# Turned output rows and key dots land in the bank of the turned probabilities instead of the K banks

**Profile.** How to read it: one execution, slowest core, us unless ns; L and a number is a source line. 1 busy time by engine, 2 the same in 40 slices (tenths; PEclk the granted TensorE clock), 3 DMA queues, 4 the chain that set the end, 5 groups by cost and what they waited for, 6 DMA issues and landing times. The chain is left out here.

```text
span 852.1 us, 15692 instructions; the slowest of 8 cores (831.0 to 852.1 us)
## 1 busy us (share of the span) xinstructions
PE 756.8 (89%) x5635; PEld 713.8 (84%) x5635; DVE 590.9 (69%) x1099; ACT 471.0 (55%) x1008; POOL 433.2 (51%) x588
## 2 busy tenths in 40 slices
PE   2989999999999999998999999979587889999886
PEld 2979998899989989988898989977476788988865
DVE  2657677686676786876767677644466999888853
ACT  3667766766657667665575747633124445636420
POOL 4674575474572754745647374423104637666330
PEclk9899999999989999999898989998899989989988
DMA  5332243232323222122111213100035215332000
GB/s 142 101 81 68 55 85 67 53 84 53 89 42 93 70 67 67 46 60 57 43 50 43 62 42 48 21 13 2 0 125 174 100 50 173 100 125 75 1 1 12
DMA packets 43943, 56.21 MB, mean 66 GB/s; under 512 B 17430, under 2 KB 29402, under 8 KB 43868
## 3 DMA queue, kind: packets, MB, share of 16 engines
q1 hardware_dynamic: 43868, 55.22, 24.4%
HBM read 52.63 MB, written 0.33 MB: 62 GB/s over the span
## 5 line engine op out<-in xcount | busy, mean ns | idle before, releaser
L638 DVE SCALAR_TENSOR_TENSOR xa_kT<-xa_kbank,xa_bk,xa_kT 64x258 fp32r<-64x258 f32 x256 | 124.4, 486 | 62.4 <-ACT xa_kT L492 58.2
L897 PEld LDWEIGHTS xa_vbank<-xa_v,xa_probsT 128*128 128x128 f32 x1024 | 126.2, 201 | 18.0 <-issue 17.6
L897 PE MATMUL xa_vbank<-xa_v,xa_probsT 128*128 128x68 f32 x1024 | 131.1, 284 | 11.4 <-DVE xa_probsT L648 11.3
L356 POOL TENSOR_TENSOR xa_ctx_lo<-xa_ctx_ring,xa_ctx_hi 128x516 fp32r<-128x516 f32 x64 | 83.6, 1306 | 79.6 <-ACT xa_ctx_hi L476 79.6
L492 ACT ACTIVATE xa_kT<-xa_kbank,xa_bk 128x516 fp32r<-128x516 f32 x128 | 88.6, 693 | 57.6 <-PE xa_kbank L852 55.8
L505 ACT ACTIVATE xa_probs<-xa_score,xa_neg_max 128x257 f32<-128x257 f32 x256 | 101.1, 487 | 16.9 <-DVE xa_neg_max L644 16.7
L366 POOL TENSOR_TENSOR xa_q_heads_twice<-xa_wk,xa_head_masks 128x512 fp32r<-128x512 f32 x64 | 65.3, 1042 | 68.9 <-DVE xa_q_lo L633 68.9
L852 PE MATMUL xa_kbank<-xa_ctx_hi,xa_wk_hi 128*128 128x258 f32 x256 | 83.1, 324 | 4.3 <-DVE xa_kT L638 3.5
L644 DVE TENSOR_REDUCE xa_neg_max<-xa_score 128x2 f32<-128x514 f32 x128 | 82.3, 683 | 4.3 <-PE xa_score L879 4.3
L379 POOL TENSOR_TENSOR xa_last_part<-xa_v_last_rows,xa_probs 128x272 f32<-128x272 f32 x64 | 42.0, 656 | 78.2 <-issue 61.9
L886 PE MATMUL xa_ptrans<-ident,xa_probs 128*128 128x128 f32 x512 | 78.0, 275 | 0.7 <-ACT xa_probsT L509 0.7
(11 more groups left out here) (308 smaller groups left out, 2062.9 us busy)
## 6 DMA issues: line engine op xcount, KB each, us to landing
xa_ctx_ring<-in_ctxT SPq DMA_DIRECT2D x64, 258.0 KB, 3.0
xa_v_last_rows<-v_last_dram SPq DMA_DIRECT2D x64, 136.0 KB, 3.8
mo_wv_raw<-in_mo_wv SPq DMA_DIRECT2D x16, 512.0 KB, 4.2
mo_wo_raw<-in_mo_wo SPq DMA_DIRECT2D x16, 512.0 KB, 4.3
xa_o_raw<-xa_o_sum SPq DMA_DIRECT2D x256, 8.5 KB, 1.8
mo_wqk_raw<-in_mo_wqk SPq DMA_DIRECT2D x4, 512.0 KB, 5.1
mo_wv_raw<-in_ff_w SPq DMA_DIRECT2D x4, 512.0 KB, 4.0
x<-in_x SPq DMA_DIRECT2D x14, 128.0 KB, 3.0
```

The costliest lines, as they stand in the source:

```text
L356: nc.gpsimd.tensor_tensor(ctx_lo[:, n % CTX_PARTS], ctx_ring[:, n % BPT], ctx_hi[:, n % CTX_PARTS].bitcast(F32), ALU.subtract).then_inc(ct ...
L638: ins = nc.vector.scalar_tensor_tensor(kT[group_rows[1 - half], n % 2, c, half], kbank[c][rows, 0:KEY_COLS], bk[rows, c:c + 1], kT[rows, n ...
L897: ins = nc.tensor.matmul(heads_out[:, gr].rearrange("p j d -> p (j d)"), probsT[:, gr // 2, 2 * kc + gr % 2], v[:, n % 2, kc, heads].rearr ...
```

**Old kernel.**

| what | value |
|---|---|
| median of 3 runs | 848.53 us (846.29 to 858.09) |
| profiled execution, its own time | 853.93 us |
| span of its slowest core (core 4) | 852.1 us |
| spans of the 8 cores | 831.0 to 852.1 us |
| granted clock of the cores | 0.944 to 0.963 |
| TensorE matmul busy | 756.8 us (89%) |
| VectorE, ScalarE, GpSimd busy | 590.9, 471.0, 433.2 us |
| TensorE busy from 100 to 500 us, in each 100 | 93.06, 95.36, 95.39, 91.05 us |
| VectorE busy in the same four | 70.99, 72.38, 73.13, 70.67 us |
| TensorE waits for VectorE's copy of turned probabilities (L897), 100 to 600 us | 8.6 us in 19 waits |

**Reference program.**

```python
# stage 1: cross attention, 16 heads of 16 features, all in float32
q = _proj_heads(query, Wq, bq) * (1.0 / math.sqrt(D))
k = _proj_heads(key, Wk, bk)
v = _proj_heads(value, Wv, bv)
attn = jax.nn.softmax(jnp.einsum('bhqd,bhkd->bhqk', q, k), axis=-1)
out = jnp.einsum('bhqk,bhkd->bhqd', attn, v)
out = out.transpose(0, 2, 1, 3).reshape(query.shape[0], query.shape[1], C)
return out @ Wo.T + bo
# stage 2: random-feature attention; one maximum over the dots of ALL keys
dd = jnp.einsum('bhnd,md->bhnm', data_n, proj)
stab = jnp.max(dd, axis=-1, keepdims=True) if is_query else jnp.max(dd)
# the whole
x = x + _L0_xattn_ref(_layernorm(x), ctx_1024, ctx_1024, ...)
x = x + _L0_attn_ref(_layernorm(x), ...)
x = x + _L0_ffn_ref(_layernorm(x), ...)
```

**Change tried.** The turned output rows go to the first half of `ptrans`, and the key dots to the whole of `ptrans`, except in the last steps, where they keep to a K bank. A key-dots product waits until VectorE has copied the second turned probabilities of its step. The turn of the output rows leaves the tile work and is issued after the sum of values of the same step. The waits for the copied output rows and the reduced dots move from before the keys of a step to before its first turn of probabilities, and each piece of tile work waits for the split of only that key half whose bank it uses.

```diff
@@ -235,6 +235,18 @@
 
         def projects_q(n):
             return turns_xn(n - 1)
+
+        def dots_step(t, c):
+
+            return BPT * (t + 3) + 1 + c
+
+        def dots_area(t, c):
+
+            return ptrans if dots_step(t, c) < BATCHES else kbank[1]
+
+        def turned_o_area(t):
+
+            return ptrans[:, 0:DIM].rearrange("p (c t) -> p c t", c=CH) if BPT * (t + 1) < BATCHES else tile_area[0]
 
         def norms_at(t, b, at):
             return b == at and (is_tile(t + EARLY) or is_tile(t - 1))
@@ -452,7 +464,7 @@
                 if t == 0:
                     act.wait_ge(late_loaded, 16 * 3)
                 for c in range(CH):
-                    ins = nc.scalar.activation(oT[:, c], tile_area[0][:, c], ACT.Identity, bias=bv[:, c:c + 1])
+                    ins = nc.scalar.activation(oT[:, c], turned_o_area(t)[:, c], ACT.Identity, bias=bv[:, c:c + 1])
                 ins.then_inc(oT_copied, 1)
 
             def copy_q(t, area):
@@ -678,7 +690,7 @@
             def reduce_dots(t, c):
                 k = CH * other(t) + c
                 dve.wait_ge(dots_ready, k + 1)
-                nc.vector.tensor_reduce(g.dots_max[:, k:k + 1], kbank[1][:, :], AX_X, ALU.max).then_inc(dots_reduced, 1)
+                nc.vector.tensor_reduce(g.dots_max[:, k:k + 1], dots_area(t, c)[:, :], AX_X, ALU.max).then_inc(dots_reduced, 1)
 
             def scale_own_bias():
                 dve.wait_ge(lk_loaded, 16 * (2 + HPC))
@@ -903,8 +915,12 @@
                     pe.wait_ge(lk_split, other(t) + 1)
                     if other(t) == 0:
                         pe.wait_ge(lk_proj_split, 1)
+                if dots_step(t, c) < BATCHES:
+                    pe.wait_ge(pT_copied[1], dots_step(t, c) + 1)
+                else:
+                    pe.wait_ge(dots_reduced, CH * other(t) + c)
                 for k, (row, proj) in enumerate(((lk_hi, lk_proj_hi), (lk_hi, lk_proj_lo), (lk_lo, lk_proj_hi))):
-                    ins = nc.tensor.matmul(kbank[1][:, :], row[:, c], proj[:, :], start=(k == 0), stop=(k == 2))
+                    ins = nc.tensor.matmul(dots_area(t, c)[:, :], row[:, c], proj[:, :], start=(k == 0), stop=(k == 2))
                 ins.then_inc(dots_ready, 1)
 
             def wait_tile_area(n, t, b):
@@ -913,46 +929,61 @@
                     pe.wait_ge(xnT_copied, turns_xn(n) + 1)
                 if projects_q(n) > 0:
                     pe.wait_ge(q_copied, projects_q(n) + 1)
-                if b == 1:
-                    if is_tile(t - 1):
-                        pe.wait_ge(oT_copied, t)
-                if b == 2:
-                    if is_tile(t - 1):
-                        pe.wait_ge(x_updated, t)
-                    if is_other(t - 3):
-                        pe.wait_ge(dots_reduced, CH * other(t - 3) + 1)
-                if b == 3:
-                    if is_other(t - 3):
-                        pe.wait_ge(dots_reduced, CH * other(t - 3) + 2)
-                    if is_other(t - 2):
-                        pe.wait_ge(lk_split, other(t - 2) + 1)
-                if b == 0:
-                    if is_other(t - 2):
-                        pe.wait_ge(ynT_copied, other(t - 2) + 1)
+                if b == 2 and is_tile(t - 1):
+                    pe.wait_ge(x_updated, t)
+                if b == 3 and is_other(t - 2):
+                    pe.wait_ge(lk_split, other(t - 2) + 1)
+                if b == 0 and is_other(t - 2):
+                    pe.wait_ge(ynT_copied, other(t - 2) + 1)
+
+            def wait_turns(n, t, b):
+
+                if n == 0:
+                    pe.wait_ge(last_copied, 1)
+                else:
+                    pe.wait_ge(pT_copied[1], n)
+                if b == 1 and is_tile(t - 1):
+                    pe.wait_ge(oT_copied, t)
+                if b == 2 and is_other(t - 3):
+                    pe.wait_ge(dots_reduced, CH * other(t - 3) + 1)
+                if b == 3 and is_other(t - 3):
+                    pe.wait_ge(dots_reduced, CH * other(t - 3) + 2)
+
+            def turn_o(t):
+                if BPT * (t + 1) < BATCHES:
+                    pe.wait_ge(pT_copied[1], BPT * (t + 1) + 1)
+                else:
+                    pe.wait_ge(k_split[0], BATCHES)
+                turn(turned_o_area(t), o_rows, o_divided, t + 1, o_turned)
 
             def tile_work(n, t, b):
-                for c in range(CH):
-                    pe.wait_ge(k_split[c], min(n + 3, BATCHES))
+                free = min(n + 3, BATCHES)
                 if turns_xn(n + 1) > 0:
+                    pe.wait_ge(k_split[1], free)
                     turn(tile_area[1], xn, xn_ready, turns_xn(n + 1) + 1, xn_turned)
                 if projects_q(n + 1) > 0:
+                    pe.wait_ge(k_split[1], free)
                     project_features(tile_area[1], wq, xnT, xnT_copied, projects_q(n + 1) + 1, q_projected)
-                if b == 0:
-                    if is_tile(t - 1):
-                        turn(tile_area[0], o_rows, o_divided, t, o_turned)
                 if b == 1:
                     if is_other(t - 3):
                         make_dots(t - 3, 0)
                     if is_tile(t - 1):
+                        pe.wait_ge(k_split[0], free)
                         project_out(t - 1)
                 if b == 2:
                     if is_other(t - 3):
                         make_dots(t - 3, 1)
                     if is_other(t - 2):
+                        pe.wait_ge(k_split[0], free)
                         project_features(tile_area[0], lk_w, ynT, ynT_copied, other(t - 2) + 1, lk_projected)
                 if b == 3:
                     if is_other(t - 1):
+                        pe.wait_ge(k_split[0], free)
                         turn(tile_area[0], yn, yn_ready, other(t - 1) + 1, yn_turned)
+
+            def turn_rows(n, t, b):
+                if b == 0 and is_tile(t - 1):
+                    turn_o(t - 1)
 
             def project_own(own, i):
                 pe.wait_ge(g.la_loaded, 16 * LA_LOADS)
@@ -1012,6 +1043,8 @@
                     keep_warm(nc, g, score[:, 3], WARM_TURNS_DRAIN[0])
                 if 0 < n <= BATCHES:
                     sum_values(n - 1)
+                if 0 < n <= LAST:
+                    turn_rows(n - 1, (n - 1) // BPT, (n - 1) % BPT)
                 if n == LAST:
                     turn(own_turn, xn, own_ready, 1, own_turned)
                     keep_warm(nc, g, score[:, 3], WARM_TURNS_DRAIN[1])
@@ -1021,10 +1054,7 @@
                 if n + 2 < BATCHES:
                     project_k(n + 2)
                 if real:
-                    if n == 0:
-                        pe.wait_ge(last_copied, 1)
-                    else:
-                        pe.wait_ge(pT_copied[1], n)
+                    wait_turns(n, t, b)
                     turn_probs(n, 0)
                 if n + 1 < BATCHES:
                     project_v(n + 1)
@@ -1033,6 +1063,7 @@
                     turn_probs(n, 1)
                 if n >= LAST:
                     tile_work(n, t, b)
+                    turn_rows(n, t, b)
                 if n == LAST + 1:
                     project_own(0, 0)
                     project_own(0, 1)
```

**Outcome.** Change in run time: +4.4%.

The changed kernel took 899.5 us in the median of its first four runs, and 889.6 us (887.36 to 892.43) in the median when it was timed again. Set against the kernel before on the same chip the ratio is 1.044 (95% interval 1.0289 to 1.0591) the first time and 1.0492 (1.0438 to 1.0547) the second: slower by 37 to 42 us. The first median holds two executions in which one die ran at a lower clock; they are left out of the ratios. The profiled execution took 884.85 us.

What follows compares the result with a forecast made beforehand. TensorE was taken to bound the cross attention. Lost cover of the dots (15 to 25 us) and ScalarE's lag (10 to 16) made 25 to 40 us, about half recovered: 848.5 + 18 = 866.5 us, range 853 to 882.

Steps and rivals of the forecast that it cites:

- relief of the K banks: Cross attention: no key-product wait for copied rows or reduced dots stands among TensorE's waits, so relief is worth about nothing.
- the key dots lose their cover: Tile work: dots must follow VectorE's copy of turned probabilities; 22 of 28 dots moved, 15 to 25 us if nothing recovered.
- ScalarE would come about 1 us late in each of 16 tiles: Output rows turn after the value sum, 2.9 us later in the sample; ScalarE's lag costs 10 to 16 us in all.
- ScalarE's later idle time, ahead of the key rounding: ScalarE has some 1.2 to 1.8 us of idle time to recover, 1.23 us of it before the key rounding.
- the way to a smaller loss: TensorE's longer pauses shorten lower-clock stretches and later waits vanish: order costs nothing, near 852 us; within 2%: 0.45.
- about half would be recovered: Of 25 to 40 us together, a late TensorE finds VectorE further ahead and waits less, leaving about 18 us.

**Why the direction was right and the size too small.**

The kernel was forecast to slow by 18 us, to 866.5 us. It slowed by 37 to 42 us (ratio 1.044, then 1.0492). Point by point.

**The main cause.** The change issues TensorE's turn of the output rows behind the value sum of the same step, and the turned rows stand first in ScalarE's queue of that step. With the turn put ahead of the value sum, in the same new bank and with the same wait for VectorE's copy, the kernel took 856.5 us against 889.6 us of the changed kernel on the same chip (ratios to the kernel before 1.0116 and 1.0492). So 33 us come from the place in the order, and 9 us from the new bank with the waits that it brings: the dots behind the copy, and the turn behind the copy.

**That relief of the K banks is worth nothing: right.** The prediction saw no wait of the key products for copied rows or reduced dots, and in no run did the freed banks show as a gain.

**That the key dots lose their cover, 15 to 25 us before any recovery, about half of it recovered: right for the dots alone, near the low end.** With the dots alone in the new bank, a typical first step of a tile (from one value sum to the next) grew from 8.2 to 9.7 us, and a tile's first steps together by 15.1 us in the mean of the eight cores. The steps behind them gave 7.3 us back, so the cross attention grew by 7.8 us. The kernel grew by less, from 851.0 to 853.6 us (ratio 1.0039); the stages behind the cross attention were 4 us shorter than in the profile before, at a higher granted clock.

**That ScalarE would come about 1 us late in each of 16 tiles, 10 to 16 us in all: this is the step that failed.** With the turn alone moved, the kernel took 883.9 us (ratio 1.0389), 33 us over the kernel before. Two things were missing from the sum.

First, the prediction followed ScalarE's order through the exponentials and the key rounding to the turned probabilities, and passed over a shorter link. ScalarE copies the next tile's queries right behind the output rows, those queries lie in a K bank, and TensorE waits for that copy before it may write the next keys. The trace of the changed kernel shows ScalarE idle for the turned rows for 66.3 us on core 0 instead of 30.8, and TensorE waiting 17.2 us in 14 waits, 1.2 us each, for a copy whose input had long been ready. The prediction booked ScalarE's later idle time, ahead of the key rounding, as slack against its lag; but TensorE met the lag before ScalarE could spend that slack. With ScalarE's two copies exchanged, the wait was gone and the kernel took 874.4 us (ratio 1.0283): 13 to 18 us of the 37 to 42 came back. Part of the lag was then met in other waits: 22.2 us ahead of the value sums (20.4 in the changed kernel) and 22.2 us ahead of the key dots (17.3).

Second, the pauses cost clock. The prediction had TensorE's pauses shorten its time at the lower clock, as the way to a smaller loss. The opposite happened. In one first step the clock fell to its lower level (granted clock 0.50, 1.2 GHz) 1.6 us behind a pause of 1.4 us, and stayed there for over 6 us, through a second pause of 1.2 us and the key products; over all first steps on core 0 25.8 us were lost to the clock instead of 1.7. From the first value sum to the last TensorE was busy 505.1 us instead of 491.2 with the same matmuls. With the same waits kept, and the pauses filled with turns of the identity, first steps ran at full clock and the kernel took 878.7 us (ratio 1.0317 instead of 1.044 to 1.049), so the fall of the clock was worth 10 to 15 us, though only against the second timing of the changed kernel do the intervals lie apart. The Trainium skill, "TensorE: Matmul & The Clock Gate", section "HAM oscillation — how this bites in real kernels", tells of a matmul kernel whose waits between its tiles send TensorE back to the lower clock every tile; this case agrees in kind, with waits for ScalarE and VectorE in the place of its waits for data. But the waits there are about 3 to 5 us long and those here 1.2 to 1.4 us, and the clock fell in 9 of the 16 first steps of core 0, not in every tile.

**That about half would be recovered: wrong for the whole.** On core 0 a tile's first steps lost 53.6 us together, the second and third steps won back 12.2, and the fourth lost 2.4 more. That is under a quarter. VectorE did idle more, but most of that was for ScalarE's rounded keys, which came late with the rest (86.9 us of waits on core 0 instead of 53.8), so that its idle time was no head start.

**What stays open.** The copy of the queries and the fall of the clock overlap (with the queries copied first, the first steps lost 5.1 us to the clock instead of 25.8), so their shares don't add up. Of the 9 us that remain with the turn ahead of the value sum, nearly all belongs to the dots: from the first value sum to the last the mean of the eight cores is 519.6 us before, 527.4 with the dots alone in the new bank, and 526.8 with the turn there too. Why the kernel with the dots alone took only 3 us more and the other one 9 is open: the difference arises behind the cross attention or between executions. Open too is why the clock falls in one first step and not in the next with the same two pauses.

**What to carry to other kernels.**

When an instruction moves behind another on one engine, look at who waits for its result, and then read that engine's whole queue: everything behind the waiting instruction is now late, even work whose inputs have long been ready. The first of it that anyone waits for is where the price starts, and not all of it: with that wait alone removed, 13 to 18 us of 37 to 42 came back. Here 2 us of value sum ahead of a turn of 0.4 us cost 33 us in 16 tiles, and exchanging two calls gave them back. And price a pause of TensorE by more than its length: look at the granted clock of the stretch behind it. Take busy time and clock by stage; over the whole span, stages that the change does not touch can hide what it cost.

**What the runs showed of the hardware.**

In one first step of the changed kernel, with pauses of 1.4 and 1.2 us within about 5 us, TensorE's clock fell to its lower level 1.6 us behind the first pause, before the second had begun, and stayed there for over 6 us, in which the spacing of the key products went from 0.12 to 0.21 us. With both pauses it fell in 9 of the 16 first steps of core 0, and 25.8 us were lost to it in them. With the second pause taken away (ScalarE's two copies exchanged) it fell in 3 of them, and 5.1 us were lost.

A single wait of about 1.3 us ahead of the turn, with the turn ahead of the value sum, left the clock at full in 14 of the 16 first steps of core 0, which lost 3.4 us. The pauses do not settle it alone: in the changed kernel two first steps of core 0 with the same pauses of 1.4 and 1.2 us took 13.6 us with a fall and 11.4 us without one.
